# Six output buffers and constant products ahead of the expert stages of a two-layer transformer kernel

### Which function is being tuned?

```python
# layer 0: top-1 of 8 experts, hidden width 512
logits = ln(x) @ Wr + br
e = argmax(logits); g = softmax(logits)[e]
x = x + g * (gelu(ln(x) @ W1[e] + b1[e]) @ W2[e] + b2[e])
# layer 1: 8 experts, each first picks its 512 best tokens, hidden width 256
e = best expert among those that picked the token, else argmax
x = x + weights[e] * (gelu(ln(x) @ W1[e]) @ W2[e])
```

### What does the change do?

Both expert stages: the output rows `yo` and their indices `ids` have six buffers instead of three, so `finish` waits for the scatter of six tiles before. And GpSimd signals TensorE before the last four of the 32 scatters of each routing; TensorE then runs 16 bf16 products of constants (128x128 by 128x512) into PSUM bank 7, whose results nobody reads, before it goes on to the experts.

```diff
--- before.py
+++ after.py
@@ -138,8 +138,8 @@
         wb = arena[:, :].rearrange("p (n c) -> p n c", n=RING)
         hT = sb("hT", [P, 2, F0])
         yb = sb("yb", [P, 2, D])
-        yo = sb("yo", [P, 3, D])
-        ids = sb("ids", [P, 3, 1], i32)
+        yo = sb("yo", [P, RING, D])
+        ids = sb("ids", [P, RING, 1], i32)
 
         ln = sb("ln", [P, 2, D])
         lnT = sb("lnT", [P, 2, P])
@@ -181,6 +181,7 @@
         search = sem("search")
         pool_passed, dve_passed, act_passed = sem("pool_passed"), sem("dve_passed"), sem("act_passed")
         yb_ready = sem("yb_ready")
+        few_left = [sem(f"few_left{r}") for r in range(2)]
 
         l_red, l_eps, l_rec = sem("l_red"), sem("l_eps"), sem("l_rec")
 
@@ -394,14 +395,16 @@
             for r, dst in ((0, sorted0), (1, sorted1)):
                 pool.wait_ge(rs("slot_ready", r), 1)
                 for t in range(NT):
+                    if t == NT - 4:
+                        pool.sem_inc(few_left[r], 1)
                     pool.indirect_dma_start(dst, bass.IndirectOffsetOnAxis(ap=slots[:, t:t + 1].bitcast(u32), axis=0),
                                             xt[:, t, :], None).then_inc(rs("scattered", r), 16)
                 target = (x_mid, out)[r]
 
                 def send(k, n, turn):
                     wait_apart(pool, rs("y_out", r), k + 1, pool_passed)
-                    pool.indirect_dma_start(target, bass.IndirectOffsetOnAxis(ap=ids[:, n % 3, :].bitcast(u32), axis=0),
-                                            yo[:, n % 3, :], None, bounds_check=NTOK - 1, oob_is_err=False)\
+                    pool.indirect_dma_start(target, bass.IndirectOffsetOnAxis(ap=ids[:, n, :].bitcast(u32), axis=0),
+                                            yo[:, n, :], None, bounds_check=NTOK - 1, oob_is_err=False)\
                         .then_inc(y_sent[r][n], 16)
                 steady(pool, 2 * RING, 1, MAXT, send, RING, 2)
                 if r == 1:
@@ -638,7 +641,14 @@
                         down(i - 3, (n - 3) % RING)
                 steady(pe, 2 * RING, 4, MAXT + 4, step, RING, 2)
 
+            def keep_busy(r):
+
+                pe.wait_ge(few_left[r], 1)
+                for _ in range(16):
+                    pe.matmul(bank[7][:, :], cb[:, IDENT:IDENT + P], cb[:, 0:512], start=True, stop=True)
+
             ranks(0, 1)
+            keep_busy(0)
             experts(0, F0)
 
 
@@ -754,6 +764,7 @@
 
             for n in range(3):
                 ranks(1, n + 1)
+            keep_busy(1)
             experts(1, F1)
 
 
@@ -1161,15 +1172,15 @@
                 def finish(k, n, turn):
                     wait(dve, rs("y_ps", r), k + 1)
 
-                    wait(dve, y_sent[r][(n - 3) % RING], 16 * (turn + 1 if n >= 3 else turn))
+                    wait(dve, y_sent[r][n], 16 * turn)
                     y = bank[4 + n % 2][:, 0:D]
                     if r == 0:
                         b2 = F + C * D + C
                         dve.tensor_tensor(yb[:, n % 2, :], y, wb[:, n, b2:b2 + D], ALU.add).then_inc(yb_ready, 1)
                         wait(dve, yb_ready, k + 1)
                         y = yb[:, n % 2, :]
-                    dve.tensor_copy(ids[:, n % 3, :], xr[:, n, ID:ID + 1].bitcast(i32))
-                    dve.scalar_tensor_tensor(out=yo[:, n % 3, :], in0=y, scalar=xr[:, n, GATE:GATE + 1],
+                    dve.tensor_copy(ids[:, n, :], xr[:, n, ID:ID + 1].bitcast(i32))
+                    dve.scalar_tensor_tensor(out=yo[:, n, :], in0=y, scalar=xr[:, n, GATE:GATE + 1],
                                              in1=xr[:, n, 0:D], op0=ALU.mult, op1=ALU.add).then_inc(rs("y_out", r), 1)
 
                 def step(i, n, turn):
```

### What did one profiled run look like?

The page is one execution under the profiler, slowest core; times in us unless marked ns, Lnnn a source line. Parts: engine busy times, 40 slices in busy tenths (PEclk is TensorE's granted clock), DMA queues, the critical chain, the costliest instruction groups (busy, mean ns, idle before and its releaser), DMA issues.

```text
span 800.8 us, 15873 instructions
## 1 busy us (share of the span) xinstructions
PE 569.9 (71%) x3715; PEld 425.2 (53%) x3715; DVE 503.9 (63%) x1815; ACT 403.2 (50%) x1476; POOL 383.4 (48%) x556
## 2 busy tenths in 40 slices
PE   4899999999999997001999659999997201004892
PEld 2677777777777765001999624455554100004772
DVE  3675566666666653501788559999998477303672
ACT  1777777777777774000766534777775200002451
POOL 1454444333433443274455456777776100574673
PEclk9999999999999999555999959999999555556997
DMA  9832100000000000012222130000000000112330
GB/s 336 287 86 82 32 2 0 0 0 0 0 0 0 0 2 1 17 54 57 56 70 67 36 98 1 1 2 0 0 0 0 1 0 0 34 54 61 85 90 25
DMA packets 37102, 32.79 MB, mean 41 GB/s; under 512 B 5784, under 2 KB 34203, under 8 KB 36800
## 3 DMA queue, kind: packets, MB, share of 16 engines
q1 hardware_dynamic: 32512, 23.73, 10.2%
q0 software_dynamic: 4544, 8.54, 3.2%
HBM read 18.45 MB, written 14.71 MB: 41 GB/s over the span
## 4 chain that ended last, share of the span: by engine, by line
DVE 20%; PE 13%; issue 12%; POOL 10%; DMA 2%; ACT 1%; DVEq 1%; POOLq 0%; ACTq 0%; SPq 0%
POOL sorted L397 7%; DVE num L1227 5%; PE bank L620 5%; PE bank L628 4%; DVE geT L1309 2%; POOL out L403 2%; DVE arena L1214 2%; DVE yl L1248 1%; DVE ph L1201 1%; DVE lden L1239 1%; DVE rdn L1243 1%; PE bank L613 1%; DVE arena L1221 1%; DVE xt L1255 1%; PE bank L669 1%
## 5 line engine op out<-in xcount | busy, mean ns | idle before, releaser
L377 POOL TENSOR_TENSOR pr<-pr,rden 128x256 f32<-128x256 f32 x64 | 39.4, 616 | 161.6 <-DVE rden L1012 160.6
L855 ACT ACTIVATE fnT<-bank 128x128 f32<-128x128 f32 x78 | 22.2, 285 | 174.2 <-PE bank L613 174.1
L397 POOL DMA_INDIRECT sorted<-xt,slots x64 | 61.7, 964 | 96.6 <-DVE slots L1142 77.7
L1003 DVE CUSTOM_DVE_ANT_0 sneg<-bank,cf 128x128 f32<-128x128 f32 (+1 forms) x256 | 76.3, 354 | 45.8 <-PE bank L493 45.6
L613 PE MATMUL bank<-cf,fn 128*128 128x128 f32 x78 | 24.3, 311 | 105.4 <-DVE fn L962 105.0
L962 DVE TENSOR_SCALAR fn<-xr 128x128 f32<-128x128 f32 x78 | 27.3, 350 | 86.2 <-DMA xr<-sorted 85.7
L780 ACT ACTIVATE pr<-sneg,mneg 128x128 f32<-128x128 f32 x128 | 50.4, 394 | 59.9 <-DVE mneg L1003 59.9
L419 POOL TENSOR_TENSOR arena<-ph,lv 128x1024 f32<-128x1024 f32 x32 | 62.4, 1950 | 28.6 <-DVE ph L1201 28.6
L470 PE MATMUL bank<-nT,wqkv_sb 128*128 128x256 f32 x256 | 71.7, 404 | 0.8 <-ACT nT L815 0.8
L613 PEld LDWEIGHTS bank<-cf,fn 128*128 128x128 f32 x78 | 11.7, 150 | 111.2 <-DVE fn L962 109.5
L620 PE MATMUL bank<-fnT,arena 128*128 128x128 f32 x468 | 69.1, 286 | 0.0
(11 more groups left out here) (188 smaller groups left out, 1448.0 us busy)
## 6 DMA issues: line engine op xcount, KB each, us to landing
sorted<-pad SPq DMA_DIRECT2D x78, 66.0 KB, 1.9
xr<-sorted SPq DMA_DIRECT2D x78, 66.0 KB, 1.8
w_sb<-in_w SPq DMA_DIRECT2D x1, 4624.0 KB, 14.0
xt<-in_x SPq DMA_DIRECT2D x4, 512.0 KB, 9.1
w_sb<-in_w SPq DMA_DIRECT2D x1, 2048.0 KB, 17.6
xt<-x_mid SPq DMA_DIRECT2D x4, 512.0 KB, 6.0
sorted<-xt,slots POOLq DMA_INDIRECT x64, 2.3
wqkv_sb<-in_wqkv SPq DMA_DIRECT2D x1, 768.0 KB, 6.5
```

The costliest lines, as they stand in the source:

```text
L397: pool.indirect_dma_start(dst, bass.IndirectOffsetOnAxis(ap=slots[:, t:t + 1].bitcast(u32), axis=0), xt[:, t, :], None).then_inc(rs("scatt ...
L1003: ins = dve.tensor_tensor_reduce(sneg[:, h % 4, tb:2 * tb + 1, :].rearrange("p n s -> p (n s)"), Sb[h % 2][:, tb * P:(2 * tb + 1) * P], ma ...
```

### What were the times without the change?

| what | value |
|---|---|
| time, median of 3 (lowest to highest) | 802.52 us (801.54 to 802.83) |
| profiled execution: its time, its span | 802.71 us, 800.8 us |
| busy: PE, DVE, ACT, POOL | 71%, 63%, 50%, 48% |
| 32 scatters ahead of the first and second expert stage, last one issued | 372.44 us, 726.53 us |
| expert stage of layer 0, first and last x_mid scatter | 384.5 us, 456.0 us |
| expert stage of layer 1, first PE instruction | 731.08 us |
| issue to landing, median: scatter into sorted, load of xr | 2.3 us, 1.8 us |
| one scatter into sorted: busy, idle before it | 0.96 us, 0.30 us |
| bf16 product of 256 columns at half clock (L602, L603), start to start | 0.19 us |
| layer 0's expert stage, 384 to 400 us: PE busy, granted clock | all of it, 1.00 |
| waits of DVE for DMA x_mid<-yo,ids in 370 to 457 us | 0.3 us in 1 |

### What did the forecast say?

The prediction took layer 0's expert stage as bound by TensorE and layer 1's by GpSimd's scatters. From 802.5 us it took 3.7 for slips and 0.3 for the clock: 798.5 us, range 795.2 to 801.2.

### Did it help?

The edit hardly moved the run time (-0.3%).

| | before | after |
|---|---|---|
| time, median of 12 runs (lowest to highest) | 801.67 us (801.11 to 802.83) | 799.50 us (797.84 to 801.64) |
| ratio, 95% interval | | 0.997 (0.9962 to 0.9978) |
| span of the profiled execution | 800.8 us | 797.8 us |
| last sorted1 scatter to first output scatter of layer 1 | 9.92 us | 9.82 us |
| first to last output scatter of layer 1 | 54.09 us | 50.86 us |

The kernel became faster by 0.3%, 1.8 to 3.0 us by the interval. In the two profiled executions the scatters of the last stage are 3.2 us shorter; the start of layer 0's stage is 0.55 us longer.

A forecast was written before the change was run, and what follows sets the result against it.

The forecast's parts named there:

- paced by scatters at 1.29 us: Layer 1's stage: a scatter takes 0.98 us and 0.30 us before it; 38 intervals would take 49.0 us, but take 54.1.
- VectorE's waits for scatters three tiles old: Layer 1's stage: VectorE needs only 1.0 us a tile at full clock, yet waited 11.4 us; six buffers let it run ahead.
- layer 0's stage, bound by TensorE, gains nothing: Layer 0's expert stage: TensorE bounds it at full clock; VectorE waited only 0.3 us for an output scatter, so buffers give nothing.
- the 4.1 us of it that the prediction quoted: Layer 1's stage: GpSimd's wait for VectorE's rows beyond the first wait, 4.1 us.
- 3.7 us off for the slips: Layer 1's stage: of 5.1 us of slips, six buffers remove 3.7 us; about 1.4 us stay.
- GpSimd's own pauses: Layer 1's stage: these and the second scatter's slip, about 1.4 us together, stay despite six buffers.
- The products: Before both stages: at most 6.1 us at half clock, delaying nothing; TensorE idles again for 3 us or more before the stage.
- begin about 9 us before the first rows: Products' start: four scatters at 1.26 us, landing 2.3 and load 1.8 before the first rows can arrive, about 9 us.
- The 0.3 us that the prediction counted for the clock: Both expert stages: gain of 0.3 us in all from the products' effect on TensorE's clock.
- expected the clock to be lost: Both expert stages: TensorE's clock is lost again before the stages or soon after their start, leaving 0.3 us for both.
- The prediction's rival: Both stages: the clock holds across the gap, each starts at full speed, about 2 us each: 794.5 us; no chance given.

### Why was the prediction right, and where it was not?

**Main cause: in layer 1's stage three output buffers leave GpSimd's scatters almost no slack, and six do.** The six buffers alone give the whole gain: 799.8 us, ratio 0.9966 (0.9953 to 0.9978), against 0.9970 with both parts; the constant products alone give 1.0004 (0.9992 to 1.0015). The prediction held in this: the last stage is paced by scatters at 1.29 us, VectorE's waits for scatters three tiles old were what disturbed the pace, and layer 0's stage, bound by TensorE, gains nothing (71.5 us before and after). The wait fell from 11.4 to 1.9 us, and the scatters of the stage from 54.1 to 50.9 us. After the change VectorE's rows were ready up to 4.9 us before GpSimd took them.

**The loop behind it**, which the prediction did not work out, comes from the runs. In a kernel with two output buffers 3.84 us pass from one use of a buffer to the next: 0.34 us to write the rows, 0.88 us until the scatter starts, 2.55 us until it has landed and VectorE goes on, and 0.07 us by which the copy of the indices comes before the rows. Three scatters at 1.29 us are 3.87 us. So the kernel before stood at the edge, and a landing only a few tenths of a microsecond later than that one could already cost time. The usual kind of slip, in the timeline of the kernel before:

```profile
742.14 0.98 POOL L403 DMA_INDIRECT out<-yo,ids  x1 [0.30 <-issue]
...
745.05 0.15 DVE L1171 COPY ids<-xr 128x1 int32<-128x1 int32 x1 [0.75 <-DMA out<-yo,ids]
745.12 0.34 DVE L1172 SCALAR_TENSOR_TENSOR yo<-bank,xr 128x128 f32<-128x128 f32 x1
...
746.34 0.98 POOL L403 DMA_INDIRECT out<-yo,ids  x1 [0.63 <-issue]
```

VectorE could go on 2.91 us after the scatter's start; the next row tile was written by 745.46 us, and its scatter began the usual 0.88 us later, 0.33 us late. The profile puts this idle time down to "issue", so GpSimd's wait for VectorE does not show all slips from late rows. Nor are the 4.1 us of it that the prediction quoted all slips: 1.5 us are the usual 0.30 us of five scatters. The longest landing is in the chain of waits, and the timeline has what followed:

```profile
751.09 3.68 DMA out<-yo,ids
```

```profile
753.86 0.98 POOL L403 DMA_INDIRECT out<-yo,ids  x1 [0.31 <-issue]
754.86 0.15 DVE L1171 COPY ids<-xr 128x1 int32<-128x1 int32 x1 [2.25 <-DMA out<-yo,ids]
...
755.58 0.33 PE L613 MATMUL bank<-cf,fn 128*128 128x128 f32 x1 [1.98 <-DVE fn L962]
...
756.15 1.01 POOL L403 DMA_INDIRECT out<-yo,ids  x1 [1.31 <-DVE yo L1172]
```

VectorE stood 2.25 us, TensorE 1.98 us, GpSimd 1.31 us, which is 1.0 us more than its usual 0.30. The clock was then 0.50 in 758 to 760 us, and rows late from TensorE cost another 0.47 us at 761.86 us. Of the 3.77 us of slips behind the second scatter, this one landing and the half clock behind it have 1.5 us, and seven landings that VectorE noticed 2.7 to 3.1 us after the scatter's start have 1.45 us.

Six buffers give the same loop 6 x 1.29 = 7.7 us. A landing of 4.01 us is in the chain after the change too. VectorE waits 1.88 us for it, and GpSimd's pace does not slip:

```profile
773.18 4.01 DMA out<-yo,ids
```

```profile
777.29 0.15 DVE L1182 COPY ids<-xr 128x1 int32<-128x1 int32 x1 [1.88 <-DMA out<-yo,ids]
...
781.04 0.98 POOL L406 DMA_INDIRECT out<-yo,ids  x1 [0.30 <-DVE yo L1183]
```

Two buffers put the loop over the edge: 1.92 us a tile, 827.6 us. The trace's landings have a median of 2.3 us. The Trainium skill's DMA: Bandwidth & Descriptors, section Anatomy of one DMA, gives about 2.0 us plus bytes / 436,000 us for a GpSimd DMA, which for 65,536 bytes is 2.15 us (an estimate by the page); the trace is near it.

**The size.** The prediction took 3.7 us off for the slips and had a gain of 4.0 us in all; measured are 1.8 to 3.0 us, and 2.4 us is the middle. The 3.7 us were all the slips of one profiled execution but those of the second scatter, late from the half clock at the start, and GpSimd's own pauses. In the profiled execution with both parts they did go (3.77 to 0.07 us of idle time), but the second scatter and the scatters longer than 0.98 us took 0.4 us more, so that 3.2 us were left. With six buffers alone the scatters became 2.4 us shorter, because a late load of sorted rows stopped VectorE for 1.75 us and the clock dropped after it; the prediction let nothing of that kind come in the slips' place. Besides, layer 0's stage sent its first rows 0.55 us later than before (0.7 us with six buffers alone). The buffers are not the reason, as kernels with three and with two buffers show 0.4 to 0.85 us too; the clock had reached 1.00 by 382 us in the execution before and was 0.93 on average in 382 to 384 us after. The execution that the prediction read, of 802.7 us, was itself 1.0 us longer than the median of twelve, 801.7 us; whether it had more slips than most is not shown. The predicted time of 798.5 us is 1.0 us under the measured one, and it started from 802.5 us, the median of three: the base was 0.8 us too high and the gain 1.8 us larger than the 2.2 us between the medians. That the two partly cancel is luck.

**The products: right outcome, wrong step.** The prediction had them begin about 9 us before the first rows, since the signal stands before the 29th scatter in the program, and end 3 us before the stage. In the trace GpSimd's sequencer, the part that reads its instructions, gives the signal 15.4 us before the 29th scatter starts; with scatters 1.26 us apart that is twelve scatters ahead. The raised semaphore said how far the sequencer had read, not what the engine had done. The Trainium skill's TensorE: Matmul & The Clock Gate, section Architectural detail, gives GpSimd's queue a depth of 8; this trace shows twelve passed but not started, and the measurement decides. So TensorE was idle for 17.2 us, the clock was back at 0.50 from 362 us on, and layer 0's stage began at 376 us at half clock, layer 1's likewise. The 0.3 us that the prediction counted for the clock were not there. That it expected the clock to be lost came true, but by a far longer idle time than it had in mind.

**Would they have worked where the prediction had them?** Not reliably. Sixteen products begun 8.2 us before the rows left 2.8 us of idle time; the clock was 0.50 at one stage's start and 1.00 at the other's, and the kernel took 799.3 us, no less than with the buffers alone by its interval. The Trainium skill's TensorE: Matmul & The Clock Gate, section What's actually happening, has the number of matmuls at the lower clock vary from run to run for one kernel; that is said of the clock's rise, and this trace shows such a spread in its fall. Begun 2.5 us later, when the 29th of the 32 scatters had landed, the sixteen gave 797.4 us; 28 of them, begun when the 27th had landed, gave the same. The prediction's rival, that the clock holds until the stage and each stage gains about 2 us, was thus real as a mechanism: the first output scatters came 2.1 and 1.2 us earlier than with the buffers alone. The kernel's median fell by 2.4 us, not by 4.

**Open.** Why some landings take 3.5 to 4.0 us instead of 2.3 was not tried. Nor was another slip of the kernel before, 0.61 us at 751.09 us: there the rows had been ready for 1.74 us, twice the usual time to a scatter's start. It comes at the same tile with two and with three buffers, and no such slip is left with six.

### What carries over to other kernels?

Count a ring of output buffers as a loop: the time to write one, to start its transfer, to land and to be noticed, against the ring's depth times the pace of the stage. In layer 1's stage the two were 3.84 and 3.87 us, and landings a few tenths of a microsecond longer than usual could stall the scatters; more buffers bought slack. In layer 0's stage, where three tiles take 5.6 us, VectorE had waited 0.3 us in all, and more buffers bought nothing. To time work of one engine by the progress of another's queue, wait for the completion of one of its instructions, not for a semaphore that its sequencer raises in passing.

### What did the runs show of the hardware that was not expected?

- GpSimd's sequencer ran twelve indirect DMAs, 15.4 us, ahead of the engine when it met a bare semaphore increment.
- From the end of the instruction that writes the rows to the start of the waiting scatter pass 0.88 us, although GpSimd is idle; back to back, scatters have 0.30 us between them. A profile that names "issue" before a scatter can hide rows that came late.
- An idle time of 2.8 us of TensorE cost the clock at one stage (0.50), and one of 2.9 us did not at the other (1.00), in one and the same execution.
